# Rotary cross attention: four rotation products contracted by TensorE, and stream 1's first gathers and sums moved behind stream 0's lead steps

### What does this kernel compute?

```python
x = x + _L0_ffn_ref(_layernorm(x), ...)          # 64 experts, 8 per token: the gathers and sums end this
x = x + _L1_attn_ref(_layernorm(x), ...)
x = x + _L1_xattn_ref(_layernorm(x), ctx_512, ...)
...
def _L1_xattn_ref(hidden_q, kv_c, Wq, w_kc_q, w_kc_kv, W_qr, W_kr, Wo):   # H 16, K 128, D_CQ 192, R 64, D_C 64
    q_hk = (hidden_q @ Wq.T).reshape(Bv, Sv, H, K)
    q_big = jnp.einsum('bshk,hkq->bshq', q_hk, w_kc_q)
    q_big = q_big * cos_q + rotate_half(q_big) * sin_q      # rotate_half: halves of 96 swapped, the first negated
    kv_r = kv_c * cos_k + rotate_half(kv_c) * sin_k
    q_r = jnp.einsum('bshq,hqr->bhsr', q_big, W_qr)
    k_r = jnp.einsum('bld,hdr->bhlr', kv_r, W_kr)
    attn = softmax(jnp.einsum('bhsr,bhlr->bhsl', q_r, k_r))
    ctx_c = jnp.einsum('bhsl,bld->bhsd', attn, kv_r)
    ...
```

### What was edited?

TensorE's keys step contracts all four areas (four matmuls into one accumulator, two on each half of the weights) and waits for VectorE's rotation itself. GpSimd's additions and their semaphore `rsum` are gone. In the function that runs two streams, the head steps of stream 1 (in steps B its eight gathers, eight sums and norm, in steps A its norm) stand behind the lead steps of stream 0 and no longer ahead of them.

```diff
--- before.py
+++ after.py
@@ -97,7 +97,7 @@
              ov_sb=4, ob_ps=2, on_sb=1, ot_ps=1, ot_sb=1, pr_ps=1)
 PER_B = dict(stats=3, rstd=3, xn=3, xnt_ps=3, xnt_sb=3, qkv_ps=1, qkv_sb=1, kq_ps=len(L1.banks), kq_sb=len(L1.banks),
              s_ps=4 + 2, s_max=4 + 4, top=2, q2_ps=2, q2_sb=2, st_ps=4 + 2, st_exp=4 + 4, pv_ps=1 + 4,
-             ov_sb=1, ob_ps=1, on_sb=1, ot_ps=1, ot_sb=1, pr_ps=2, kv_sb=1, kt_ps=1, kt_sb=1, qb_ps=2 * XJ, rope=2 * XJ, rsum=2 * XJ, qk_ps=XJ, qk_sb=XJ,
+             ov_sb=1, ob_ps=1, on_sb=1, ot_ps=1, ot_sb=1, pr_ps=2, kv_sb=1, kt_ps=1, kt_sb=1, qb_ps=2 * XJ, rope=2 * XJ, qk_ps=XJ, qk_sb=XJ,
              nm3=1, nm_ps=1, nm_sb=1, cn_sb=4, ct_ps=2, ct_sb=2)
 
 OFF = {L0: dict(kq=0, s=0, q2=0, ov=0, ob=0, pv=0), X0: dict(kq=len(L0.banks), s=8, q2=2, ov=2, ob=1, pv=8),
@@ -164,11 +164,12 @@
             do(*((0, pa) if which == 0 else (1, pb)), *step)
 
     turn()
-    for u in range(2):
-        for step in head:
-            do(u, -1, *step)
+    for step in head:
+        do(0, -1, *step)
     for step in steps[:lead]:
         do(0, 0, *step)
+    for step in head:
+        do(1, -1, *step)
     with eng.Fori(0, PAIRS - 1) as p:
         turn()
         both(steps[lead:], p, steps[:tail], p)
@@ -571,12 +572,6 @@
                     norm_rstd(SB, u, p, 2)
                 elif what == "rnorm":
                     norm_rstd(SB, u, p, 3)
-                elif what == "keys":
-
-                    SB[u].wait(pool, "rope", p, 2 * a + 2)
-                    for k in range(2):
-                        pool.tensor_tensor(rp[u][:, 2 * k], rp[u][:, 2 * k], rp[u][:, 2 * k + 1], ALU.add) \
-                            .then_inc(stream[u]["rsum"], 1)
 
             two_streams(pool, B_HEAD, B_STEPS, LENGTH_B, LAG_B, step_b, chain.turn)
 
@@ -963,17 +958,17 @@
                     project(SB, u, p, w_pr1)
                 elif what == "keys":
 
-                    s.wait(pe, "rsum", p, 2 * a + 2)
+                    s.wait(pe, "rope", p, 2 * a + 2)
                     if a == 0:
                         s.wait(pe, "kt_sb", p, 1)
                     if a >= 2:
                         s.wait(pe, "qk_sb", p, a - 1)
                     for j in range(2):
-                        for k in range(2):
+                        for k in range(4):
                             for e in range(2):
                                 last = pe.matmul((PC, PD)[a % 2][u][64 * e:64 * e + 64, 128 * j:128 * j + 128],
-                                                 wqk[:, k, 4 * a + 2 * j + e, :], rp[u][:, 2 * k, 2 * j + e, :], start=(k == 0),
-                                                 stop=(k == 1), skip_group_check=True)
+                                                 wqk[:, k // 2, 4 * a + 2 * j + e, :], rp[u][:, k, 2 * j + e, :], start=(k == 0),
+                                                 stop=(k == 3), skip_group_check=True)
                     last.then_inc(sg_["qk_ps"], 1)
                 elif what == "big":
```

### Where does the old version spend its time?

One profiled execution on the slowest core, in us unless ns is written; L12 is line 12 of the kernel. 1 busy time (PEld: TensorE's weight loads), 2 busy tenths in 40 slices (PEclk: granted clock), 3 DMA queues, 4 the chain that ended last, 5 costly groups with the idle time before them and its releaser, 6 DMA issues.

```text
span 1526.9 us, 19677 instructions
## 1 busy us (share of the span) xinstructions
PE 1172.0 (77%) x6882; PEld 875.3 (57%) x6882; DVE 685.6 (45%) x1783; ACT 396.7 (26%) x792; POOL 247.0 (16%) x310
## 2 busy tenths in 40 slices
PE   5977777778778399627677776777677867999998
PEld 3545454445455189515565665566556755777776
DVE  5034544644655356444445445544454423333333
ACT  2444434335344122103112210221031112111111
POOL 0000220220220400121431134024302200000000
PEclk9999778778788599859887877797689978999999
DMA  7630000000010289610000000001100000111111
GB/s 217 193 124 1 28 28 0 27 27 0 26 49 27 74 310 376 252 38 1 29 6 23 0 27 21 7 0 27 27 0 1 1 1 22 39 43 43 43 39 46
DMA packets 50384, 85.59 MB, mean 56 GB/s; under 512 B 9956, under 2 KB 28541, under 8 KB 50345
## 3 DMA queue, kind: packets, MB, share of 16 engines
q1 hardware_dynamic: 44201, 69.31, 13.6%
q0 software_dynamic: 6144, 15.77, 3.3%
HBM read 59.85 MB, written 26.22 MB: 56 GB/s over the span
## 4 chain that ended last, share of the span: by engine, by line
PE 58%; DVE 18%; issue 7%; POOL 7%; ACT 3%; DMA 3%; SPq 2%; DVEq 0%; POOLq 0%; ACTq 0%
PE bank L1058 9%; PE bank L1079 6%; PE bank L988 5%; PE bank L738 5%; POOL karea L578 4%; PE bank L974 3%; PE bank L918 3%; DVE nmx L1129 3%; DMA yg<-xrows 2%; PE bank L754 2%; PE bank L772 2%; PE bank L1033 2%; PE bank L803 2%; DVE karea L1311 2%; PE bank L781 2%
## 5 line engine op out<-in xcount | busy, mean ns | idle before, releaser
L1129 DVE TENSOR_REDUCE nmx<-bank 128x4 f32<-128x512 f32 x160 | 107.7, 687 | 81.2 <-PE bank L772 79.0
L988 PE MATMUL bank<-xnT,wqc 128*96 128x128 f32 x1024 | 142.7, 300 | 0.0
L988 PEld LDWEIGHTS bank<-xnT,wqc 128*96 128x96 f32 x1024 | 134.7, 185 | 6.0 <-DVE karea L1311 3.4
L614 ACT ACTIVATE PT<-bank 128x512 f32<-128x512 f32 x160 | 94.6, 598 | 117.7 <-PE bank L803 60.0
L516 POOL TENSOR_TENSOR var<-mv,eps 128x1 f32<-128x1 f32 x48 | 9.0, 188 | 639.9 <-DVE mv L1112 639.9
L1440 DVE TENSOR_TENSOR karea<-karea,bank 128x512 f32<-128x512 f32 x50 | 34.4, 689 | 167.8 <-PE bank L1058 167.8
L578 POOL TENSOR_TENSOR karea<-karea 96x512 f32<-96x512 f32 x64 | 80.4, 1276 | 162.7 <-DVE karea L1311 162.7
L1311 DVE TENSOR_TENSOR karea<-bank,cosq 96x512 f32<-96x512 f32 x64 | 44.0, 687 | 139.4 <-PE bank L974 76.7
L1079 PE MATMUL bank<-ye,karea 128*128 128x256 f32 x400 | 99.5, 392 | 0.0
L974 PE MATMUL bank<-karea,wqk 96*64 96x128 f32 x512 | 45.0, 331 | 69.7 <-POOL karea L578 69.7
L1058 PE MATMUL bank<-qT,wh 128*128 128x512 f32 x200 | 89.0, 445 | 2.4 <-DVE wl L1431 2.4
(11 more groups left out here) (250 smaller groups left out, 2251.1 us busy)
## 6 DMA issues: line engine op xcount, KB each, us to landing
area<-in_w_e SPq DMA_DIRECT2D x40, 320.0 KB, 4.6
xrows<-zrow SPq DMA_DIRECT2D x8, 1024.0 KB, 11.4
yg<-xrows SPq DMA_DIRECT2D x16, 512.0 KB, 5.4
area<-in_w_gu SPq DMA_DIRECT2D x25, 256.0 KB, 2.6
yrows<-ye SPq DMA_DIRECT2D x8, 512.0 KB, 4.9
yrows<-area SPq DMA_DIRECT2D x8, 512.0 KB, 4.9
ye<-in_w_d SPq DMA_DIRECT2D x25, 128.0 KB
more<-in_w_e SPq DMA_DIRECT2D x8, 320.0 KB, 4.9
```

The costliest lines, as they stand in the source:

```text
L614: act.activation(PT[u][:, n % 4], (PA, PB)[n % 2][u][:].rearrange("p (g t) -> p g t", g=4), ACT.Exp, scale=a.scale).then_inc(sg_["st_exp"], 1)
L988: last = pe.matmul((PA, PB)[half][u][0:HQ, 128 * h:128 * h + 128], wqc[:, c, lo:lo + HQ], xnT[u][:, c, :], start=(c == 0), stop=(c == KC - 1))
L1129: dve.tensor_reduce(nmx[u][:, 4 * n:4 * n + 4], (PA, PB)[n % 2][u][:].rearrange("p (g t) -> p g t", g=4), AX.X, ALU.max, negate=True).then ...
```

### How long did it take before?

| what | before |
|---|---|
| median of 3 executions | 1524.48 us (1521.68 to 1534.67) |
| profiled execution, its time | 1528.73 us |
| its span in the profile | 1526.9 us |
| TensorE matmul busy | 1172.0 us (77%), 6882 instructions |
| VectorE busy | 685.6 us (45%) |
| ScalarE busy | 396.7 us (26%) |
| GpSimd busy | 247.0 us (16%) |
| mean granted TensorE clock | 0.851 of full |

### What happened to the run time?

New time over old: 0.9462, so faster.

The changed kernel takes 1445.16 us as the median of four executions (1442.83 to 1448.68), against 1527.11 us of the kernel before (1521.68 to 1534.67; one execution more than in the table above). The ratio is 0.9462, with a 95% interval of 0.9414 to 0.951: 82 us less. That is faster than the forecast's whole range, which began at 1464 us.

The account below looks back on a forecast made before the run. No engine was taken as full; TensorE's in-order queue stopped at every key product for GpSimd's addition. Rotation 60 - 41 = 19 us, start 7 and clock 8 sum to 34 us saved: 1490 us predicted, range 1464 to 1510.

Parts of the forecast that it names:

- the wait for the additions goes: Decoder's second layer: removing 64 GpSimd additions, which TensorE's key products wait for, takes 60 us off the chain that ended last.
- the key products twice: Decoder's second layer: as many key matmuls again add 45.0 us of TensorE, 41 us of it on the path.
- stream 1's start behind stream 0's lead: Once, before the loop: VectorE reads stream 0's projection earlier, freeing 13.7 us; 6.2 us of summing and normalising leave about 7.
- TensorE's clock rises: Loop passes: TensorE, stopping less often, is granted 0.82 instead of 0.80, saving 2.6 us a pass, 8 us in three.
- The strongest objection: TensorE's waits were really for VectorE's rotation: only 30 of 69.7 us go, 45 us of matmuls come, giving 1533 us.

### Why was the prediction wrong?

The main cause of the 82 us: GpSimd's additions are gone, and they cost the kernel in two ways, of which the forecast counted one. TensorE waited for them, worth 72 us. And with nobody waiting they still cost 37 us, since VectorE's own instructions were held while an addition ran. The added matmuls took 42 us of that back, and the new order of the streams gave the rest. So the step of the forecast that failed is its price of the additions: 60 us, all of it TensorE's wait, where the runs show 109 us (90 us if they are taken out of a kernel without the added matmuls). In the following sums, the first three steps lead from the kernel with the new order alone (1512.28 us) to the changed one (1445.16 us).

| term | forecast, us | measured, us | kernels compared |
|---|---|---|---|
| the wait for the additions goes | -60 | -72 | 1554.46 with additions, wait and doubled key products; 1482.35 with additions that nobody waits for |
| the additions themselves go, with nobody waiting for them | not counted | -37 | 1482.35; 1445.16 without the additions |
| the key products twice | +41 | +42 | 1512.28 with additions and wait; 1554.46 with the products twice |
| stream 1's start behind stream 0's lead | -7 | -13 to -16 | 1525.57 before, 1512.28 with the new order alone; 1460.98 with the new rotation alone, 1445.16 |
| TensorE's clock rises | -8 | within the terms above | |
| sum | -34 | -80 to -83 | |

**Left out: what the additions did to VectorE.** The forecast priced 64 additions only by what the chain of waits put down to GpSimd. When GpSimd made as many additions of other data into a dead tile, with nobody waiting, the kernel took 1482.35 us and not 1445.16 us. VectorE's busy time per pass rose from 66.53 to 73.64 us, the level of the kernel before (73.58 us): small instructions of 0.18 us took 1.1 to 1.3 us when an addition had just begun, about the length of one addition. When GpSimd's queue was only held up for 2.6 to 2.95 us at the same places, without moving data, the kernel took 1445.98 us. So it is not that norms and gathers stood behind the additions. The Trainium skill has this rule in "SBUF — State Buffer", section "Who interferes with whom": a VectorE instruction with two inputs in SBUF contends with a GpSimd instruction that reads SBUF, a VectorE instruction with at most one input there does not unless it is in a mode that uses both of VectorE's ports, and whoever issues first has the shared ports for its whole instruction while the other is blocked. The trace agrees: the subtraction of two SBUF tiles went from 0.18 to 1.26 us, while five rotations with one input in PSUM that began while an addition ran took 0.67 to 0.69 us, as without additions.

In the whole kernel with additions that nobody waits for, 29 VectorE instructions that began while an addition ran were longer than the changed kernel's of the same kind, by 25.4 us together; in the kernel before there are 29 as well, with 25.7 us. So at most some 26 of the 37 us are stretched instructions directly. In one loop pass they are 7 us, and that pass is 10.2 us longer (136.50 against 126.26 us); TensorE was busy in it for 107.94 us and not 103.84 us with the same 880 records, at a granted clock of 0.88 and not 0.89, which points to time at its lower clock as part of the rest. No run splits it further.

**Mis-sized: the wait.** The chain gave GpSimd 3.9% of the span, 60 us, and the forecast took that as the worth of the wait. It is 72 us. The chain counts the additions' own time, and not what the stop does to TensorE afterwards. The 1024 key records were busy for 85.0 us in the kernel with additions, wait and doubled products, and for 65.2 us in the one whose additions nobody waits for. The loop passes were granted 0.79 to 0.85 in the first and 0.87 to 0.89 in the second.

**Right in size, but only beside the wait: the matmuls.** The forecast of 41 us for the second set of key products holds in a kernel that waits for the additions: there it cost 42 us. In the kernel without additions it cost 23 us (1445.16 us with all four products, 1421.86 us with two). Taken in this other sequence, additions and wait together are worth 90 us (1512.28 to 1421.86 us), and the sum is the same 67 us. So 19 us belong to both parts at once, at least in part through the clock: the second set of key records added 85.0 - 42.6 = 42.4 us of TensorE busy time with the wait and 63.0 - 35.0 = 28.0 us without.

**Mis-sized: the clock.** The forecast raised the granted clock of a pass from 0.80 to 0.82 and booked 8 us. It rose to 0.89. The kernel with half of the key products has 0.89 too, and the one with all of them and additions that nobody waits for has 0.87 to 0.89; so what raised it is the stall that went, not the work that came. The Trainium skill, "TensorE: Matmul & The Clock Gate", section "HAM oscillation — how this bites in real kernels", tells of a kernel that starts each tile at the lower clock behind its wait for data; the trace agrees for part of the steps: with additions, wait and doubled products, 10 of 32 key steps ran at 1.2 GHz nearly from end to end, where the same 32 records took 3.68 us and not 1.90 us; in the changed kernel none did.

**Mis-sized: the start.** The forecast freed 13.7 us at the entry and charged 6.2 us for the sums and the norm of stream 1, which it put in front of stream 1's first step. In the profile the time from layer 1's first gather to stream 0's first cross attention norm became 11.6 us shorter, so that only 2.1 of the 13.7 us were lost: VectorE did the moved sums beside stream 0's softmax on ScalarE and TensorE, from 674.22 us on. With the new order alone, each later loop pass of the profiled execution was also 3 us shorter; whether the order did that or executions differ by as much is not shown.

**The strongest objection** was that TensorE's waits would turn into waits for VectorE's rotation, so that only 30 of 69.7 us would go. They did turn into such waits, but of 11.5 us in all.

### What carries over to other kernels?

Price an engine's instruction by three things: who waits for it, what the waiting engine's clock does after the stop, and whom it blocks while it runs. The chain of waits shows the first alone; for the last, look for the same small instruction at two durations, and for one engine's busy time that rises without a new instruction. To measure it, keep the instruction, give it dead data and let nobody wait; a second run that holds up only the queue tells the data from the queue. And the price of added TensorE work depends on how often TensorE stops near it, so measure it in the kernel that it will stand in: here 23 us or 42 us for the same matmuls.

### What did the runs show of the hardware?

- The same number of added key matmul records, 512, cost 42 us in a kernel in which TensorE waited for GpSimd's additions ahead of each step, and 23 us in the kernel without additions.
- Forty semaphore increments held GpSimd's queue for 2.6 to 2.95 us and cost the kernel nothing measurable (1445.98 against 1445.16 us).
